# A gram from products of 64 by 64 columns, and dots in parts of 8 groups

### What is the reference?

```python
e = jnp.stack([tbl_0[ids[:, 0]], ..., tbl_31[ids[:, 31]]], axis=1)   # 512 x 32 x 256
dots = jnp.einsum('bnd,bmd->bnm', e, e)
z = dots[:, iu, ju]                                  # i < j: 496 a sample
h = jnp.concatenate([z, dense_ctx], axis=1)          # 512 x 512
h = jnp.maximum(h @ W_top1 + b_top1, 0.0)            # 512 x 512
h = jnp.maximum(h @ W_top2 + b_top2, 0.0)            # 512 x 256
y = h @ W_top3                                       # 512 x 1
```

### Which lines change?

A gram product takes 64 columns, the 32 fields of two samples, against themselves, so a group is two products a chunk in place of four, and a sample's own 32 by 32 dots are the blocks on the diagonal. A group takes 64 columns of a PSUM bank in place of 32, so a bank holds 8 groups, and every part of the dots is 8 groups (16 parts in place of 11). Block 0's moves come at pairs 21 to 24 in place of 20 to 23.

```diff
--- before.py
+++ after.py
@@ -50,9 +50,7 @@
 RING = 10
 
 PARTS = tuple((BLOCK_GROUPS * b + first, BLOCK_GROUPS * b + end) for b in range(BLOCKS)
-              for first, end in (((0, 16), (16, 32)) if b < BLOCKS - 2 else
-                                 ((0, 16), (16, 24), (24, 32)) if b < BLOCKS - 1 else
-                                 ((0, 8), (8, 16), (16, 24), (24, 32))))
+              for first, end in ((0, 8), (8, 16), (16, 24), (24, 32)))
 
 
 SET = 32
@@ -134,7 +132,7 @@
 
 DOTS_AT = dots_by_pair()
 
-MOVE_AT = {**{FIRST_PAIR[1] + 4 + n: ((0, n),) for n in range(MOVES)},
+MOVE_AT = {**{FIRST_PAIR[1] + 5 + n: ((0, n),) for n in range(MOVES)},
            **{FIRST_PAIR[2] + 4 + n: ((1, n),) for n in range(MOVES)},
            FIRST_PAIR[3] + 1: ((2, 0), (2, 1)), FIRST_PAIR[3] + 2: ((2, 2), (2, 3))}
 
@@ -241,7 +239,7 @@
 
 
         xt_ps = psum("xt_ps", [P, 2, CHUNKS, 2, P])
-        gram_ps = psum("gram_ps", [P, 3, 16, FIELDS])
+        gram_ps = psum("gram_ps", [P, 3, 8, 2 * FIELDS])
         hot_ps = psum("hot_ps", [P, 4, BLOCK])
 
         act_ps = psum("act_ps", [P, 4, BLOCK])
@@ -320,17 +318,19 @@
 
             first, end = PARTS[part]
             for q, jq in [(q, jq) for q in quads for jq in range(QUADS)][piece[0]:piece[1]]:
+                own = FIELDS * (q % 2)
                 if first < BLOCK_GROUPS * (BLOCKS - 1):
                     last = copy(
                         z_by_quad[FIELDS * jq:FIELDS * (jq + 1), q, first:end, :].rearrange(
                             "p g (h s) -> p g h s", s=FOURS),
-                        gram_ps[FIELDS * q:FIELDS * (q + 1), part % 3, 0:end - first, :].rearrange(
+                        gram_ps[FIELDS * q:FIELDS * (q + 1), part % 3, 0:end - first, own:own + FIELDS].rearrange(
                             "p g (h j s) -> p j g h s", j=QUADS, s=FOURS)[:, jq])
                     continue
                 lo = 1 if jq == 0 else 0
                 last = copy(
                     z_by_quad[FIELDS * jq:FIELDS * (jq + 1), q, first:end, lo:SLOTS],
-                    gram_ps[FIELDS * q:FIELDS * (q + 1), part % 3, 0:end - first, SLOTS * jq + lo:SLOTS * (jq + 1)])
+                    gram_ps[FIELDS * q:FIELDS * (q + 1), part % 3, 0:end - first,
+                             own + SLOTS * jq + lo:own + SLOTS * (jq + 1)])
             return last
 
         def copy_own(copy, pair, places):
@@ -434,9 +434,9 @@
                     pe.wait_ge(z_act, part - 2)
 
                 for k in range(CHUNKS):
-                    for q in range(QUADS):
-                        x = group_xt[:, k, q, :]
-                        last = nc.tensor.matmul(gram_ps[FIELDS * q:FIELDS * (q + 1), part % 3, at, :],
+                    for half in range(2):
+                        x = group_xt[:, k, 2 * half:2 * half + 2, :].rearrange("p q f -> p (q f)")
+                        last = nc.tensor.matmul(gram_ps[2 * FIELDS * half:2 * FIELDS * (half + 1), part % 3, at, :],
                                                 x, x, start=(k == 0), stop=(k == CHUNKS - 1))
                 last.then_inc(gram_done, 1)
```

### What does the profiler show before the change?

The page is one execution under the profiler, slowest core; times in us unless marked ns, Lnnn a source line. Parts: engine busy times, 40 slices in busy tenths (PEclk is TensorE's granted clock), DMA queues, the critical chain, the costliest instruction groups (busy, mean ns, idle before and its releaser), DMA issues.

```text
span 162.3 us, 7925 instructions
## 1 busy us (share of the span) xinstructions
PE 140.0 (86%) x3214; PEld 119.7 (74%) x3214; DVE 91.5 (56%) x277; ACT 46.4 (29%) x143; POOL 112.5 (69%) x124
## 2 busy tenths in 40 slices
PE   5995995899799797499999989699849888999894
PEld 5995984688688685488898866488627776878683
DVE  1391335359737568019674884267884655646742
ACT  0003010225021441103371541154750511413540
POOL 4777777777777777777777777777777777777000
PEclk9999999999999999559999999789999999999999
DMA  1589679887844734436767744433444433344100
GB/s 34 162 263 344 231 213 292 275 291 200 266 147 134 252 110 121 118 104 179 229 183 232 241 128 131 110 106 113 122 106 119 121 117 100 101 114 114 42 4 5
DMA packets 11444, 25.45 MB, mean 157 GB/s; under 512 B 3102, under 2 KB 4718, under 8 KB 11408
## 3 DMA queue, kind: packets, MB, share of 16 engines
q0 software_dynamic: 5616, 15.34, 32.7%
q10 hardware_dynamic: 4860, 9.14, 17.4%
q1 hardware_dynamic: 932, 0.47, 1.2%
HBM read 24.72 MB, written 0.00 MB: 152 GB/s over the span
## 4 chain that ended last, share of the span: by engine, by line
PE 44%; DMA 25%; POOL 14%; issue 8%; ACTq 4%; DVE 2%; ACT 2%
DMA rows<-tables,idx 22%; POOL rows L406 14%; PE hot_ps L475 12%; PE xt_ps L424 10%; PE gram_ps L439 8%; PE hot_ps L524 4%; PE act_ps L505 3%; ACTq L811 3%; DMA z<-z 2%; DVE z L324 1%; DMA first_ids_sb<-first_ids 1%; ACTq L372 1%; PE gram_ps L524 1%; PE act_ps L555 1%; PE dve_ps L505 1%
## 5 line engine op out<-in xcount | busy, mean ns | idle before, releaser
L406 POOL DMA_INDIRECT rows<-tables,idx x117 | 111.7, 955 | 36.9 <-issue 26.8
L424 PE MATMUL xt_ps<-ident,rows 128*128 128x128 f32 x232 | 40.3, 286 | 13.3 <-DMA rows<-tables,idx 13.0
L424 PEld LDWEIGHTS xt_ps<-ident,rows 128*128 128x128 f32 x232 | 27.2, 145 | 18.9 <-DMA rows<-tables,idx 16.6
L475 PE MATMUL hot_ps<-mask,hot_sb 128*128 128x128 f32 x256 | 37.7, 295 | 3.4 <-ACT hot_xt L848 3.4
L340 DVE COPY xt<-xt_ps 128x512 f32<-128x512 f32 (+1 forms) x32 | 21.8, 682 | 29.3 <-PE xt_ps L424 28.9
L475 PEld LDWEIGHTS hot_ps<-mask,hot_sb 128*128 128x128 f32 x256 | 32.3, 200 | 4.7 <-issue 3.5
L439 PEld LDWEIGHTS gram_ps<-xt 128*32 128x32 f32 x1920 | 21.4, 114 | 11.2 <-issue 9.8
L439 PE MATMUL gram_ps<-xt 128*32 128x32 f32 x1920 | 28.2, 201 | 0.8 <-DVE xt L340 0.5
L324 ACT COPY z<-gram_ps 32x128 f32<-32x128 f32 (+1 forms) x56 | 19.4, 346 | 7.1 <-PE xt_ps L424 3.5
L351 DVE COPY last_xt<-xt_ps 128x64 f32<-128x64 f32 x28 | 7.6, 273 | 24.4 <-PE xt_ps L424 23.8
L324 DVE COPY z<-gram_ps 32x128 f32<-32x128 f32 (+1 forms) x56 | 19.2, 342 | 0.9
(11 more groups left out here) (71 smaller groups left out, 79.7 us busy)
## 6 DMA issues: line engine op xcount, KB each, us to landing
single_rows<-tables SPq DMA_DIRECT2D x320, 1.0 KB
hot_sb<-hot_tables ACTq DMA_DIRECT2D x8, 512.0 KB, 5.8
w_sb<-w ACTq DMA_DIRECT2D x8, 256.0 KB
rows<-tables,idx POOLq DMA_INDIRECT x117
w_packed_sb<-w_packed ACTq DMA_DIRECT2D x5, 256.0 KB
single_rows<-tables ACTq DMA_DIRECT2D x64, 1.0 KB
hot_ids_sb<-hot_ids ACTq DMA_DIRECT2D x2, 256.0 KB, 5.1
w_sb<-w ACTq DMA_DIRECT2D x1, 512.0 KB, 4.1
```

The costliest lines, as they stand in the source:

```text
L406: pool.indirect_dma_start(rows[:, n % RING, :], None, tables, bass.IndirectOffsetOnAxis(idx[:, fetch:fetch + 1], 0)).then_inc(rows_landed[ ...
L424: last = nc.tensor.transpose(xt_ps[:, fetch // 2 % 2, k, fetch % 2, :], x[:, P * k:P * (k + 1)], ident[:])
L475: last = nc.tensor.matmul(hot_ps[:, k, :], hot_sb[:, l, c, P * k:P * (k + 1)], mask[:, unit % MASKS, c, :], start=(c == 0), stop=(c == HOT ...
```

### How long did it take before?

| what | value |
|---|---|
| time, median of 3 runs | 164.28 us (164.16 to 164.62) |
| profiled execution, its own time | 164.1 us |
| its span in the profile | 162.3 us |
| instructions | 7925 |
| TensorE matmul busy | 140.0 us (86%), 3214 |
| TensorE weight loads busy | 119.7 us (74%), 3214 |
| VectorE busy | 91.5 us (56%), 277 |
| ScalarE busy | 46.4 us (29%), 143 |
| GpSimd busy | 112.5 us (69%), 124 |
| chain that ended last, by engine | PE 44%, DMA 25%, POOL 14%, issue 8%, ACTq 4% |

### What was predicted before the run?

GpSimd's gathers and TensorE were taken to tie at the end, with TensorE's chain unbroken from 138.2 us; 0.06 us more a pair over seven pairs and the last gram, about 0.45 us, gave 164.7 us, range 163.9 to 165.6.

### Did it help?

The kernel now needs 0.57% more time.

The changed kernel takes 165.16 us, median of 9 runs (165.0 to 165.48), against 164.26 us (163.79 to 164.62, 10 runs) for the kernel before: a ratio of 1.0057, 95% interval 1.0044 to 1.0071. It is 0.9 us slower.

The account below looks back on a forecast made before the run.

Parts of the forecast that it names:

- TensorE and the gathers stand in a tie at the end: Last rows land at 151.99 us, last transposes run at 152.04; TensorE's chain is unbroken from 138.2, so slower grams cost in full.
- a faster gram would gain almost nothing: At the end, TensorE arrives just when the last gathered rows do, so speeding up the gram gains almost nothing.
- a wide gram costs 0.06 us more a pair: Gram of a pair: 16 passes of 64 columns at twice 14 ns take 0.45 us, against 0.39 us before.
- the sum is 0.45 us, which gave 164.7 us: Extra gram time over the seven pairs behind 138.2 us and the last gram: about 0.45 us.
- the smaller copies cost nothing: Half-size dots copies add 7.6 us on VectorE and ScalarE, in stretches where GpSimd sets the pace; last parts keep their size.
- the later moves bring nothing: Block 0's later moves remove TensorE's 3.1 us wait near 66 us, but GpSimd doesn't stall there, so nothing reaches the end.
- the strongest way to a faster kernel: Passes bound by their number: 16 wide ones take 0.3 us or less, TensorE runs ahead, about 163.7 us; faster outcome's chance 0.13.

### Why was the prediction right in its direction and small in one term?

**The main cause.** A gram of a pair made of 16 passes of 64 by 64 columns takes 0.615 us, one of 32 passes of 32 by 32 columns 0.39 us. Before, TensorE and the gathers reached the last transposes together, so in the last 25 us there was no slack to hide this. The change as a whole measured 165.16 us against 164.26 us. With narrow products back, and all else of the change kept, the kernel took 163.98 us (ratio 0.9995, 0.9964 to 1.0026, to the kernel before, which took 164.0 us beside it). With wide products in the last block alone it took 165.9 us (ratio 1.01, 1.0039 to 1.0161), and with wide products everywhere but there 163.78 us (ratio 0.9982, 0.9953 to 1.0011).

The clock has no part in this loss. From 125 to 153 us the granted clock was 1.00, its level of 2.4 GHz, in the profiles of both kernels. Where it did differ the changed kernel was better off: before, TensorE waited 3.1 us for a ScalarE copy until 67.2 us, and the granted clock was 0.50, the level of 1.2 GHz, from 66 to 72 us; in the changed kernel it stayed at 1.00. The kernel with wide products in the first three blocks had 1.00 up to 153 us too, and with a ratio of 0.9982 (0.9953 to 1.0011) it was not faster by more than its interval.

**That TensorE and the gathers stand in a tie at the end, so that a slower gram costs in full: held. That a faster gram would gain almost nothing was not tried.** The gathers' pace did not change (0.95 us and 0.30 us between them in both kernels, the last starting at 149.23 before and 148.36 after), and the last transposes moved from 152.04 to 153.15. Wide products ahead of the last block left no mark on the time; those of the last block made it.

**That a wide gram costs 0.06 us more a pair: this is the step that failed.** It measured 0.23 us (0.615 less 0.39), four times as much. The forecast took 14 ns for a pass of 64 columns in four tiles, from the last dense product, and doubled it for two tiles. The doubling came close as a number: with weights of 32 columns and 64 moved in four tiles a gram took 0.58 us, 18.2 ns a pass, and twice that is 36.4 ns, against 38.5 ns measured. The 14 ns did not carry over. In the dense product four passes side by side share one slice of weights and only the moved matrix changes, while each gram product brings weights of its own; this difference stands in the code, but no run took it away alone, so it is a candidate and not a shown cause. What is shown is that a wider weight side costs as much as a wider moved side: with 64 columns of weights and only 32 moved a gram still took 0.59 us. Whether that comes from the width of the weights or from two tiles in place of four stays open. The changed kernel's weight loads last 137 ns in the mean, those of before 114 ns.

The Trainium skill, TensorE: Matmul & The Clock Gate, section LDWEIGHTS, states that a weight load's time grows with its columns. The two means agree in direction: in these two kernels 32 more columns are 23 ns. The Trainium skill, TensorEngine Tiling (Array Packing), section Tiling Modes, gives two tiles of 64 columns or four of 32, which can load and multiply independently. No run here shows that independence: narrow passes that only went to and fro between two of the four tiles took 12.8 ns against 12.2, so they lost hardly anything by it.

**That the sum is 0.45 us, which gave 164.7 us: too small by this term, and partly saved by luck.** The lines of before, from the chain of waits and from the timeline:

```profile
139.05 1.09 PE act_ps L582 x8
...
150.58 0.39 PE gram_ps L439 x32
150.97 0.14 PE act_ps L547 x6
```

```profile
150.51 0.46 PE L439 MATMUL gram_ps<-xt 128*32 128x32 f32 x32
150.79 0.32 PE L547 MATMUL act_ps<-tail_sb,first_row 128*32 128x64 f32 x7
```

From the dense layer behind the pair at 138 us (L582) to the last transposes (L628) TensorE took 12.99 us before (139.05 to 152.04) and 14.73 us after (138.42 to 153.15): 1.74 us more. All of it is the wide product's: with narrow products and all else of the change this stretch took 12.99 us again. Six grams of 0.23 us are 1.38 of it. The other 0.36 us lie beside the grams: narrow products of the next step start while a narrow gram still runs (0.28 us behind its start at 150.51 before), and behind a wide gram they start when it is through (0.62 us behind its start at 150.94 after). Against this 1.74 us stand 0.63 us by which TensorE reached that dense layer earlier, because before it had waited for rows until 138.2 and in the later profile the gathers ran 0.87 us ahead. 1.74 less 0.63 is the 1.11 us by which the last transposes moved; 0.09 us of that was made up behind them, and the time moved by 0.9 us. The gathers' lead is not the wide product's: with narrow products the last gather started at 148.48. What set them ahead of the one profile of before was not tried.

That the time came to lie within 163.9 to 165.6 us is in part luck. With the measured 0.23 us in place of 0.06 us, the forecast's own sum over eight grams gives 1.8 us and about 166.1 us, above that range; the lead of 0.63 us, which the forecast did not have, brought the time back. The likeliest outcome by the forecast, a time within 0.3% of before (chance 0.45), did not come; the slower one (chance 0.42) did, by 0.57%.

**That the smaller copies cost nothing, and that the later moves bring nothing: both together held.** The kernel with both and with narrow products stands at 0.9995 of the kernel before. VectorE's work grew by 5.7 us there (91.5 to 97.2 us) without a trace of it in the time, and TensorE's waits for the ScalarE copy behind the lookup fell from 3.4 us to 1.0 us in the changed kernel, also without reaching the end. The two could hide a small gain and a small loss of each other within an interval of 0.3% to either side; they were not run apart.

**That the strongest way to a faster kernel was a bound by the number of passes, with a gram of 0.3 us or less: it did not occur.** 16 wide passes took 0.615 us, 32 narrow ones 0.39 us, so the number alone bounds nothing here.

### What carries over to other kernels?

Price a matmul of a new shape from one that has the same width of weights, the same columns moved and weights that change as often; here a row of the same shape whose weights are shared gave 14 ns for a pass that took 18.2 ns in a gram. Halving the number of products by making them twice as wide, with half of the result thrown away, was a loss here: a pass went from 12.2 to 38.5 ns. And before counting such a cost over the whole kernel, find the last moment at which the engine waits for its input, since what it does ahead of a wait is hidden there. A slower engine uses up such waits: the last one ended at 138.2 us before the change and at 131.4 us after it, so whoever counts such a cost from the profile of before has to ask which waits it will use up.

### What did the runs show of the hardware?

- Passes of a float32 gram, each pass with its own weights (chains of waits): 32 columns of weights and 32 moved 12.2 ns, 32 and 64 18.2 ns, 64 and 32 36.9 ns, 64 and 64 38.5 ns. Passes of 32 columns of weights ran in four tiles, those of 64 in two. Doubling either side of a product brought the gram of a pair from 0.39 to 0.58 or 0.59 us; doubling the other side too added only 0.03 us.
- The narrow products behind a narrow gram start while it still runs (0.28 us behind its start), those behind a gram with 64 columns of weights when it is through (0.62 us). Beside the grams' own time this came to 0.36 us over six of them.
- In the kernel before, TensorE's granted clock fell to 0.50 late in a wait of 3.1 us and stayed there from 66 to 72 us; a gram took 0.59 us there in place of 0.39 us. The kernel with wide products in the first three blocks had no such stretch, and its time was the same within its interval (ratio 0.9982, 0.9953 to 1.0011).
- Where TensorE had slack, in the first three of four blocks, every pair could be made 0.23 us dearer without any change of the time that shows (ratio 0.9982, 0.9953 to 1.0011).
